# Order of TensorE's work in the attention rounds: scores, row transposes, projection and values

### Which function is being tuned?

```python
q = (layernorm(x) @ Wq + bq)                       # 16 heads of 16
k, v = split(ctx @ Wkv + bkv)
attn = softmax(einsum('bqhd,bkhd->bhqk', q, k) / 4)
x = x + einsum('bhqk,bkhd->bqhd', attn, v) @ Wp + bp
xf = layernorm(layernorm(x), ln_g, ln_b)
scores, idx = top_k(xf @ router_w, 2); gate = softmax(scores)
for e in range(8):                                  # each on its own tokens
    h = layernorm(xf, g[e], b[e])
    x += gate_e * (((h @ W1[e] + b1) * silu(clip(h @ W2[e] + b2))) @ Wo[e] + bo)
```

### What was edited?

TensorE: in most rounds the transposes of xn and xf move from the end of the round to behind the first half of the scores of the next round. The ten key blocks of the values are cut in two calls: blocks 0 to 3 come ahead of the projection and the places, blocks 4 to 9 behind them. GpSimd: in odd rounds the norm roots come ahead of spreading the values.

```diff
@@ pool_program
+                if i <= NT + 3:
+                    roots(i)
                 if i % 2 and 0 <= i // 2 + 1 < BATCH:
                     spread_values(i // 2 + 1)
-                if i <= NT + 3:
-                    roots(i)
@@ pe_program
-            def values(i):
+            def values(i, blocks):
                 b = i // 2
-                if i:
+                if i and blocks[0] == 0:
                     e.wait_ge(attn_made, i)
-                if i % 2 == 0:
+                if i % 2 == 0 and blocks[0] == 0:
                     e.wait_ge(v_spread, 6 * (b + 1))
-                for k in range(KB):
+                for k in blocks:
...
-                mm.then_inc(values_mm, 1)
+                if blocks[-1] == KB - 1:
+                    mm.then_inc(values_mm, 1)
@@
+            def behind_scores(i):
+                return 0 <= i + 1 < NT - 1
+
+            def transpose_rows_of_blocks(i):
+                if 0 <= i + 3 < NT:
+                    transpose_xn(i + 3)
+                if 0 <= i - 4 < NT:
+                    transpose_xf(i - 4)
@@ round_first
                 if 0 <= i < NT:
                     scores(i, 0)
+                if behind_scores(i - 1):
+                    transpose_rows_of_blocks(i - 1)
@@ round_second
+                if 0 <= i - 1 < NT:
+                    values(i - 1, range(0, 4))
                 if 0 <= i - 2 < NT:
                     project(i - 2)
                 if i % 2 == 0 and 0 <= i // 2 - 4 < PAIRS:
                     place_pair(i // 2 - 4)
                 if 0 <= i - 1 < NT:
-                    values(i - 1)
+                    values(i - 1, range(4, KB))
@@ round_third
-                if 0 <= i + 3 < NT:
-                    transpose_xn(i + 3)
-                if 0 <= i - 4 < NT:
-                    transpose_xf(i - 4)
+                if not behind_scores(i):
+                    transpose_rows_of_blocks(i)
```

### Where does the old version spend its time?

How to read it: one execution, slowest core, us unless ns; L and a number is a source line. 1 busy time by engine, 2 the same in 40 slices (tenths; PEclk the granted TensorE clock), 3 DMA queues, 4 the chain that set the end, 5 groups by cost and what they waited for, 6 DMA issues and landing times.

```text
span 948.0 us, 19262 instructions
## 1 busy us (share of the span) xinstructions
PE 899.9 (95%) x6200; PEld 805.2 (85%) x6200; DVE 753.8 (80%) x1763; ACT 656.4 (69%) x1336; POOL 410.8 (43%) x649
## 2 busy tenths in 40 slices
PE   5999999999998899999999999999999999999974
PEld 3888888888886787888989999898998998989973
DVE  2678888888987789787978898877877778779952
ACT  3667867867765674766868777766776777768841
POOL 3555587787775747340332322404234052042222
PEclk9899999999997999999999999999999999999988
DMA  5232333333354355653756564817838468177232
GB/s 146 57 65 51 65 91 73 88 91 74 74 144 139 135 184 184 171 129 109 208 140 207 108 187 119 273 46 199 298 64 262 171 178 270 51 192 235 78 69 25
DMA packets 132624, 129.16 MB, mean 136 GB/s; under 512 B 59984, under 2 KB 117408, under 8 KB 132384
## 3 DMA queue, kind: packets, MB, share of 16 engines
q1 hardware_dynamic: 119648, 110.36, 38.5%
q0 software_dynamic: 12864, 17.44, 10.0%
HBM read 102.01 MB, written 25.36 MB: 134 GB/s over the span
## 4 chain that ended last, share of the span: by engine, by line
PE 84%; DVE 6%; issue 4%; ACT 2%; POOL 2%; SPq 1%; DMA 0%; POOLq 0%; DVEq 0%; ACTq 0%
PE bank L1909 35%; PE bank L1953 18%; PE bank L1769 6%; PE bank L1709 4%; PE bank L1691 4%; PE bank L1901 3%; PE bank L1746 3%; PE bank L1736 2%; PE bank L1878 2%; PE bank L1941 2%; PE bank L1792 2%; PE bank L1797 1%; PE bank L1781 1%; PE bank L1805 1%; DVE maxes L1202 1%
## 5 line engine op out<-in xcount | busy, mean ns | idle before, releaser
L841 POOL DMA_INDIRECT out_rows<-yo,token x68 | 114.2, 1680 | 387.4 <-ACT yo L1089 318.6
L1909 PE MATMUL bank<-xh,wh 128*128 128x512 f32 (+1 forms) x672 | 235.3, 350 | 5.8 <-DVE gate_in L1573 3.1
L1909 PE MATMUL bank<-xl,wh 128*128 128x512 f32 (+1 forms) x672 | 229.7, 342 | 4.0 <-issue 4.0
L1909 PE MATMUL bank<-xh,wl 128*128 128x512 f32 (+1 forms) x672 | 229.2, 341 | 0.0
L1549 DVE TENSOR_TENSOR wl<-raw,wh 128x1024 fp32r<-128x1024 f32 x126 | 152.3, 1219 | 12.5 <-ACT wh L1020 11.6
L1953 PE MATMUL bank<-wh,hh 128*128 128x256 f32 x512 | 146.3, 286 | 1.8 <-DVE yo L1608 1.1
L1909 PEld LDWEIGHTS bank<-xh,wh 128*128 128x128 f32 x672 | 129.0, 192 | 19.7 <-DVE gate_in L1573 5.2
L1909 PEld LDWEIGHTS bank<-xh,wl 128*128 128x128 f32 x672 | 128.7, 191 | 19.0 <-issue 4.1
L1953 PE MATMUL bank<-wh,hl 128*128 128x256 f32 x512 | 144.8, 283 | 0.0
L1953 PE MATMUL bank<-wl,hh 128*128 128x256 f32 x512 | 144.8, 283 | 0.0
L1909 PEld LDWEIGHTS bank<-xl,wh 128*128 128x128 f32 x672 | 129.1, 192 | 11.0
(11 more groups left out here) (188 smaller groups left out, 1868.9 us busy)
## 6 DMA issues: line engine op xcount, KB each, us to landing
raw<-in_W SPq DMA_DIRECT2D x42, 1024.0 KB, 6.4
raw<-in_Wo SPq DMA_DIRECT2D x25, 1024.0 KB
whole<-in_W SPq DMA_DIRECT2D x8, 1024.0 KB, 8.7
xs<-in_x SPq DMA_DIRECT2D x32, 128.0 KB, 2.7
out_rows<-x SPq DMA_DIRECT2D x32, 128.0 KB, 2.2
shared<-z_rows SPq DMA_DIRECT2D x7, 520.0 KB, 5.7
bo_row<-in_bo SPq DMA_DIRECT2D x25, 128.0 KB
k_blocks<-k_parts SPq DMA_DIRECT2D x128, 19.2 KB
```

The costliest lines, as they stand in the source:

```text
L841: e.indirect_dma_start(out=out, out_offset=bass.IndirectOffsetOnAxis(ap=token[j % 4][:, s:s + 1], axis=0), in_=yo[j % 2][:, s, :], in_offs ...
L1909: mm = e.matmul(ps[:, h * cols:(h + 1) * cols], ws[split_before(j) % 2][:, w, c, m * P:(m + 1) * P], xx[j % 2][:, c, 0:cols], start=(h == ...
```

### What were the times without the change?

| | |
|---|---|
| time, median of 3 runs | 956.3 us (955.45 to 957.5) |
| profiled execution: its own time, span | 949.78 us, 948.0 us |
| TensorE matmul busy over the span | 899.9 us, 95% |
| VectorE, ScalarE, GpSimd busy | 753.8, 656.4, 410.8 us |
| 100 to 200 us: TensorE, VectorE, ScalarE, GpSimd busy | 98.98, 88.79, 72.92, 73.00 us |
| 300 to 360 us: TensorE, VectorE, ScalarE, GpSimd busy | 52.24, 50.88, 41.62, 33.17 us |
| mean granted clock of TensorE | 0.978 |

### What did the forecast say?

A VectorE-TensorE loop was taken to bound odd-to-even half rounds, TensorE the others: +0.7 us a pair over some 11 pairs, +8 us, early pairs -1, expert-stage rounds perhaps +1, roots 0, giving 963 us, range 952 to 970.

### What happened to the run time?

The edit saved 0.63% of the run time.

The changed kernel takes 948.0 us (median of 16 runs, 944.23 to 953.41) against 954.62 us (median of 16, 951.46 to 958.16): a ratio of 0.9937, 95% interval 0.992 to 0.9953. Forecast were 963 us and a range of 952 to 970.

The account below looks back on a forecast made before the run.

Parts of the forecast that it names:

- brings y forward, which is off this loop: 0: Norm roots ahead of the spreading on GpSimd bring ScalarE's y forward, outside the loop through x1 and second scores: 0 us.
- the later projection: In every round the projection, after four of ten value blocks, ends about 0.9 us later; VectorE idles about 0.8 us before x1.
- That loop: Odd to even round: x1, 6.4 us of unbroken VectorE work, second scores, projection; 9.05 us becomes 9.9, TensorE alone 8.7.
- the sum: Pair from 17.7 to about 18.4 us, some 11 pairs before the expert stage: +8 us; early pairs -1, expert-stage rounds perhaps +1.
- The wait of xf for the context copy: Odd rounds: first scores cover xf's wait for ScalarE's copy, saving 0.3 us a pair, 16 pairs, about 5 us at most.
- Three early pairs: Three early pairs of attention rounds gain 0.3 us each, -1 us.
- The strongest way to the other side: VectorE has enough slack to absorb the later x1, so only the removed wait counts: about 951 us; no separate chance given.
- 0.74 for slower: Chance given that the whole kernel becomes slower by over 0.2%; faster by over 0.2% got 0.18, within 0.2% 0.08.

### Why was the prediction wrong?

**The main cause.** What made the kernel faster is the one edit that the prediction gave 0 us: the norm roots ahead of spreading the values on GpSimd. With this edit alone in the kernel before, the time is 949.39 us (0.9919 of before, 0.9887 to 0.995), against 948.0 us (0.9937, 0.992 to 0.9953) for the whole change. The rest of the change, all of TensorE's new order without it, takes 979.13 us (1.0207, 1.0147 to 1.0267).

**The step that failed: "brings y forward, which is off this loop: 0".** The prediction forecast 963 us because the later projection would lengthen a loop from 9.05 to 9.9 us. That loop runs from x1 on VectorE over the softmax's first subtraction to TensorE's second scores and projection. It took the 6.4 us of VectorE work in it as fixed, and the order on GpSimd as outside it. But 0.84 us of it was no work of VectorE: chiefly, a cast of 4 elements per partition took 0.46 us and a subtraction of 2 elements 0.66 us, beside GpSimd's multiplies. With the roots first the multiplies start 1.11 us behind the cast instead of 0.60 us ahead of it, and the two take 0.17 and 0.16 us. That is about what the loop lost to the later projection: from x1 to x1 it takes 214.26 - 205.30 = 8.96 us, not 9.9, and the pair of rounds takes 17.64 us, not 18.4. The durations stood in the trace of before; rows that took three to four times as long as their neighbours of the same size were the sign.

The Trainium skill, "SBUF — State Buffer", section "Who interferes with whom", says that VectorE and GpSimd share a pair of SBUF ports under an exclusive lock: a VectorE instruction with two SBUF inputs contends with a GpSimd instruction that reads SBUF, and a cast in a two-port mode contends with GpSimd too. The traces agree: with three memsets put on GpSimd ahead of the roots, which moved its work on xf beside the routing, a GpSimd multiply ended at 120.16 us and an add at 120.96 us, and VectorE's two operations beside them, a subtraction of 0.74 us and a sum of 0.68 us, at 120.18 and 121.00 us. Whether the cast of this kernel enters such a mode no row shows; it was held, for 0.53 us beside a memset too.

**Why undoing that edit cost 31 us and not 8.** The changed kernel with the old order on GpSimd takes 979.13 us, 31 us more by the medians (some 26 us by the ratios). Undone, the loop is as the prediction had it, and so are the pairs without a fall of the clock: three of them took 18.27, 18.37 and 18.54 us (forecast 18.4), and with 1.8 us of GpSimd multiplies on constants put ahead of the roots, and the spreading left behind them, a pair took 18.50 us. What the sum had left out is TensorE's clock. With those multiplies, the granted clock was 0.50, that is 1.2 GHz, from 164 to 172 us, behind a wait of 0.92 us, and that pair took 22.65 us. The run has three such pairs and takes 966.87 us (1.012, 1.0078 to 1.0163); with the order put back there are five, of 22.3 to 24.0 us, and they make 28 of the 34 us by which its profiled execution (984.0 us) is longer than the changed kernel's. The first of the five follows a wait of 1.07 us for copies of the keys, the spreading having waited 4.71 us for its load: late loads add to what the spreading alone costs. The Trainium skill, "TensorE: Matmul & The Clock Gate", section "What's actually happening", says that the clock depends on how busy the array has been recently; the trace agrees in that the fall came right behind a wait, but two earlier waits of 0.92 us in the same run were followed by none, so that no run here says which wait brings one.

**The other way, by y.** In the order before, the norm roots stand behind the load of the values and behind 1.8 us of spreading; ScalarE's y waits for the roots, its copies of keys stand behind y in program order, and TensorE's router logits need the bank those copies read. A second profile of the kernel before (958.45 us) has this chain: load 1.01 us late, y 1.57 us late, TensorE idle for 0.69 us, and a pair of 18.67 us instead of 17.70. The putting back of the old order in the changed kernel has it too, with waits of TensorE of 1.07 and 1.13 us. The wait for the load alone is not the cause: with it ahead of the roots and only the spreading behind, the kernel before took 946.7 us (0.9923, 0.989 to 0.9957) and the changed one 949.34 us (0.9937, 0.9915 to 0.996); most of that waiting lies before 100 us, so long waits in later rounds are not tested.

**What is open.** In the changed kernel the held VectorE operations are enough for a cost: with the multiplies ahead of the roots TensorE waited for VectorE five times between 100 and 280 us (4.5 us) and never for copies of the keys. How much the late y adds is not settled: memsets in place of the multiplies, meant to make the roots late without holding VectorE, also took 968.15 us (1.0124, 1.0068 to 1.0179), but held it too and shifted other GpSimd work into it.

In the kernel before, the held operations do not explain the gain of the roots alone. They are held in eight pairs of its first profile, and those take 17.69 to 17.82 us, against 17.69 to 17.72 with the roots first: TensorE's old order left VectorE slack for it. Its first profiled execution (949.78 us) was nearly free of what its timed runs meet, and the second (958.45 us) shows what that can be: two pairs lengthened by the late y (18.67 and 18.30 us), and two with a short fall of the clock (19.28 us each) for which no wait of TensorE is seen. That the 6 us of the gain lie in these is read from one execution, and what brings the short falls stays open.

**The other terms.** The later projection was right in mechanism and size: VectorE stands 0.69 and 0.85 us before x1, forecast 0.8. The wait of xf for the context copy went, forecast 0.3 us in each pair. Three early pairs gained it, 0.26 to 0.34 us each against the kernel with the transposes moved back; but the regular pair gained only 0.06. Two terms take most of it back: second scores of even rounds start 1.12 us behind the start of the matmul that makes a batch entry's values instead of 0.96, probably waiting for VectorE (the view shows no idle time there), and the cut adds 0.09 us in a round with places (3.35 us from the cut values or the projection to what follows the values, 3.26 before). With the transposes moved and the values in one piece the pair is 17.71 us, since the projection then waits 0.17 us for the copy of the queries; with the values cut and the transposes unmoved it is 17.69 us. Neither TensorE edit showed a gain beyond the runs' spread: without the moved transposes the kernel took 947.62 us (0.9909, 0.9876 to 0.9943), without the cut values 952.36 us (0.996, 0.9935 to 0.9985).

**The range.** The strongest way to the other side was named as slack on VectorE that absorbs the later x1, with 951 us. The time came out on that side, at 948.0 us, but not by that sum: the slack was made by the edit on GpSimd, and the removed wait brought 0.06 us in a regular pair and not 0.3. An edit that touches a shared resource of the engine in the critical loop should have moved the chances far from 0.74 for slower.

### What carries over to other kernels?

Before taking an engine's work in a loop as fixed, compare each small operation with its own shortest duration in the same trace; one that takes three times as long is held by something, here by GpSimd's work beside it. An edit that moves work on GpSimd by a microsecond or two then counts on VectorE's path. On an engine that runs its instructions in order, bulk work ahead of urgent work (here spreading ahead of the roots) can look free in one profile and cost where the bulk work starts late, as in the second profile of the kernel before: put what others wait for first. Where a matmul stream waits near a microsecond, allow for half clock behind it as well, here some 4 us for each fall of the clock. And where the profiled execution is faster than every timed run, as here, take a second profile before the sum is made.

### What did the runs show of the hardware that was not expected?

- An operation on 2 elements per partition can take 0.66 to 0.74 us instead of 0.15 us, beside GpSimd multiplies or adds of 153 to 256 elements.
- Six GpSimd multiplies with no effect on any data, 1.8 us in a pair of rounds of 17.6 us, on an engine busy for 43% of the span, raised the time by 19 us.
- The same wait did not always bring the clock down: with the multiplies in front, TensorE waited 0.92 us in three pairs running; two of them stayed at full clock (18.68 and 18.50 us), and the third took 22.65 us.
- VectorE was held beside memsets too, which read nothing: a cast of 4 elements took 0.53 us instead of 0.17.
- Two executions of the same kernel, both profiled, took 949.78 and 958.45 us.
